# Small-head attentions as 32-row groups: score pairs, operands spread by matmul, a full-array matmul ahead of every second maxima tile

### Which function is being tuned?

```python
# B, S, D, H, DH = 2, 512, 128, 16, 8; per batch b and head h
q, k, v = source @ Wq + bq, source @ Wk + bk, source @ Wv + bv
q, k = rotate(q, by="token")      # layer 2 only, which is causal as well
q, k = rotate(q, by="head")       # layer 3 only
s = q[b, h] @ k[b, h].T / sqrt(DH)            # 512 x 512
p = exp(s - max(s, axis=-1)) / sum(...)       # softmax over the keys
att[b, h] = p @ v[b, h]
```

### What does the change do?

The projecting stage is gone; its work is done at the head of the attention stage, one batch after the other, and units go batch by batch. Layer 2's rotation is made from a second projection by weights with swapped columns; layer 3's is folded into the weights, on GpSimd, beside the norm before. Four heads are stacked in row groups of 32: high, high/low, low in 24 rows, two rows for the maximum. A 0/1 matmul spreads the parts into these groups, in place of row copies and masking. A head's maxima and scores are matmuls on its own 32 rows. Scores come in pairs, each pair in two banks, with one exponential over both. Every second maxima tile is led by a full-array bf16 matmul into the same bank, whose result is overwritten. The initial stage and the ternary stage no longer write the constant rows of the key stack, some tables are loaded later, and layer 2's weights lie in the table that is loaded during the ternary stage.

```diff
-    def project_stage(source, wq, wk, wv, bq, bk, bv, cos=None, sin=None, restore=False):
...
-    def attention_stage(scale, causal=False, guard=False):
+    def attention_stage(source, w_qkv, bq, bk, bv, turned=False, folded=False, causal=False, guard=False):
...
-        units = [(b, g) for g in range(4) for b in range(B)]
+        units = [(b, g) for b in range(B) for g in range(4)]
...
-        MX_BANKS = [0, 1, 2]
-        ST_BANKS = [3, 4, 5]
+        NS = 8
+        NT_M = QT * NJ
+        AHEAD = 3
+        MX, PVB = (4, 5, 6), 7
+        COPY, TURN, EXPAND, FLUSH, SPLIT, ROWS = 1, 2, 3, 5, 5, 6
...
+        def s_bank(item):
+            return 2 * (s_at[item] % 2)
...
+        def max_tile(u, i):
+
+            q, j = divmod(i, NJ)
+            return q, (j + 2) % NJ
...
-                    for j in range(1, 4):
-                        pool.tensor_scalar(KS[0:96, s, j, :], k_base(g)[0:96, tok], K("stack")[0:96, j:j + 1],
-                                           None, ALU.mult).then_inc(*built.up())
...
+                def expand(u):
+                    b, g = units[u]
+                    r = slice(32 * g, 32 * g + 32)
+                    s_free(("expand", u))
+                    for n in range(2):
+                        pe.wait_ge(*lo_done.at(2 * b + n + 1))
+                        to = bank[:, s_bank(("expand", u)) + n, :]
+                        pe.matmul(to, rows_of[n][0][r, :], his[n][r, tok(b)], start=True, stop=False)
+                        pe.matmul(to, rows_of[n][1][r, :], los[n][r, tok(b)], start=False, stop=True
+                                  ).then_inc(*ex_done.up())
+
+                def max_one(u, i):
+                    q, j = max_tile(u, i)
+                    if i == 0:
+                        pe.wait_ge(*stack_done.at(2 * u + 2))
+                    m_free(("max", u, i))
                     keys = (q + 1) * P if causal else S
...
+                    r = slice(32 * j, 32 * j + 32)
+                    to = m_bank(("max", u, i))
+                    if i % 2 == 0:
+                        pe.matmul(to.rearrange("p (a b) -> p a b", b=P), identb[:, :],
+                                  identb[:, :].unsqueeze(1).broadcast_to([P, QT, P]), start=True, stop=True)
+                    ins = pe.matmul(to[:, 0:keys], stacked(u, 0)[r, q * P:(q + 1) * P], stacked(u, 1)[r, 0:keys],
                                     start=True, stop=True)
...
+                def place_maxima(u):
+
+                    pe.wait_ge(*mp_done.at(u + 1))
+                    s_free(("rows", u))
+                    if u == 0:
+                        pe.wait_ge(*late_used.at(2))
+                    at = s_bank(("rows", u))
+                    pe.matmul(bank[:, at, :], ident_r, stacked(u, 0), start=True, stop=False, skip_group_check=True)
+                    for q in range(QT):
+                        ins = pe.matmul(bank[:, at, q * P:(q + 1) * P], max_flat[:, q, :], ident_r, start=False,
+                                        stop=True, skip_group_check=True)
+                    ins.then_inc(*mt_done.up())
...
+                    for a in range(2):
+                        j = 2 * jj + a
+                        r = slice(32 * j, 32 * j + 32)
+                        to = bank[:, s_bank(("scores", u, s)) + a, :]
+                        ins = pe.matmul(to[:, lo:S], stacked(u, 1)[r, kt * P:(kt + 1) * P], QM[r, u % 2, lo:S],
+                                        start=True, stop=True)
...
                 for u in range(NU):
-                    for n in range(NG):
-                        scores(u, n)
-                        if n % NJ == 1 and u * QT + n // NJ >= 1:
-                            values(*divmod(u * QT + n // NJ - 1, QT))
...
+                    for s in range(NS):
+                        scores(u, s)
+                        if s % 2 == 1 and u * QT + s // 2 >= 1:
+                            values(*divmod(u * QT + s // 2 - 1, QT))
+                        for v, i in maxima_of(u, s):
+                            max_one(v, i)
+                        if s == TURN and u >= 1:
                             turn_result(u - 1)
+                        if s == EXPAND and u + 2 < NU:
+                            expand(u + 2)
+                        if s == FLUSH and u >= 1 and flush_of(u - 1):
                             flush(u - 1)
+                        if s == ROWS and u + 1 < NU:
+                            place_maxima(u + 1)
...
-                    act.activation(probs[:, kt % 2, j, lo:S], bank[:, ST_BANKS[m % NS], lo:S], ACT.Exp, scale=scale
-                                   ).then_inc(*exp_done.up())
+                    act.activation(probs[:, kt % 2, 2 * jj:2 * jj + 2, lo:S], bank[:, at:at + 2, lo:S], ACT.Exp,
+                                   scale=scale).then_inc(*exp_done.up())
...
-                dve.wait_ge(*v_clear.at(1))
-                constant_rows(dve)
...
+    attention_stage(x_feat, W("l2_attn", 0, 384), None, None, None, turned=True, causal=True)
...
+                   beside=fold_rotation if l == 3 else None)
...
+    attention_stage(x_feat, W("l3_qkv"), C("l3_bqkv", 0), C("l3_bqkv", 1), R("l3_bv"), folded=True)
```

More of the change, by code:

```diff
@@ L84 @@
 K_AT, K_N = offsets(CONSTS)
+K0_N = sum(n for _, n in CONSTS_0)
+K1_N = sum(n for _, n in CONSTS_1)
+K2_N = sum(n for _, n in CONSTS_2)
 CAUSAL = -1.0e10
@@ L106, in shape_constants @@
     put("sel", (row == np.arange(16)) | (row == 32 + np.arange(16)))
[L107 to L108 removed]
+    head, dim = row % 32 // DH, row % DH
+    col = np.arange(P)[None, :]
+    for name, blocks in (("q_hi_rows", (0, 2)), ("q_lo_rows", (1,)), ("k_hi_rows", (0, 1)), ("k_lo_rows", (2,))):
+        put(name, sum((col == 32 * head + DH * i + dim).astype(np.float32) for i in blocks))
+    put("one_rows", (row % 32 == 24) | (row % 32 == 25))
     token = np.arange(P)
@@ L508, in _ @@
                     sp.wait_ge(*stored.at(32))
-        signals.settle()
-    def project_stage(source, wq, wk, wv, bq, bk, bv, cos=None, sin=None, restore=False):
[L517 to L591, removed]
-                    pool.memset(QM[96:128, :, :].bitcast(F32), 0.0)
-                    marked_rows(pool)
@@ new lines, in attention_stage, with tok, stacked @@
+        his, los = (parts["q_hi"], parts["k_hi"]), (parts["q_lo"], parts["k_lo"])
+        rows_of = ((turners[:, 0, :], turners[:, 1, :]), (turners[:, 2, :], turners[:, 3, :]))
+        ident_r = turners[:, 4, :]
+        sel_flat = sel[:, :, :].rearrange("p a n -> p (a n)")
+        k_all = KS[:, :, :, :].rearrange("p a b n -> p (a b) n")
+        max_flat = max_rows[:, :, :, :].rearrange("p q j r -> p q (j r)")
+        def tok(b):
+            return slice(b * S, (b + 1) * S)
+        def stacked(u, n):
+            if n == 1:
+                return k_all[:, u, :]
+            tile, at = (sel_flat, u) if u < 4 else ((gate_parts, u - 4) if u < 6 else (x_lo, u - 6))
+            return tile[:, at * S:(at + 1) * S]
@@ new lines, in attention_stage @@
+        s_items = [("expand", 0), ("expand", 1), ("rows", 0)]
+        m_items = [("max", 0, i) for i in range(NT_M)] + [("max", 1, i) for i in range(2 * AHEAD)]
+        for u in range(NU):
+            for s in range(NS):
+                s_items.append(("scores", u, s))
+                n = u * NT_M + 2 * (s + AHEAD)
+                m_items += [("max", 1 + m // NT_M, m % NT_M) for m in (n, n + 1) if 1 + m // NT_M < NU]
+                if s == TURN and u >= 1:
+                    m_items.append(("turn", u - 1))
+                if s == EXPAND and u + 2 < NU:
+                    s_items.append(("expand", u + 2))
+                if s == FLUSH and u >= 1 and flush_of(u - 1):
+                    s_items.append(("flush", u - 1))
+                if s == ROWS and u + 1 < NU:
+                    s_items.append(("rows", u + 1))
@@ new lines, in attention_stage, with m_bank, maxima_of @@
+        m_items.append(("turn", NU - 1))
+        s_items.append(("flush", NU - 1))
+        s_at = {item: i for i, item in enumerate(s_items)}
+        m_at = {item: i for i, item in enumerate(m_items)}
+        def s_bank(item):
+            return 2 * (s_at[item] % 2)
+        def m_bank(item):
+            return bank[:, MX[m_at[item] % 3], :]
+        def max_tile(u, i):
+            q, j = divmod(i, NJ)
+            return q, (j + 2) % NJ
+        def maxima_of(u, s):
+            n = u * NT_M + 2 * (s + AHEAD)
+            return [(1 + m // NT_M, m % NT_M) for m in (n, n + 1) if 1 + m // NT_M < NU]
@@ L1049, in scores, with project @@
-                def scores(u, n):
-                    kt, j = divmod(n, NJ)
-                    m = u * NG + n
-                    if n == 0:
-                        pe.wait_ge(*m_ready.at(u + 1))
-                    if m >= NS:
-                        pe.wait_ge(*exp_done.at(m - NS + 1))
-                    lo = kt * P if causal else 0
-                    st = bank[:, ST_BANKS[m % NS], :]
```

(145 more changed lines are left out.)

375 lines of the change are left out of this document (186 added, 189 removed).

### What does the profiler show before the change?

How to read it: one execution, slowest core, us unless ns; L and a number is a source line. 1 busy time by engine, 2 the same in 40 slices (tenths; PEclk the granted TensorE clock), 3 DMA queues, 4 the chain that set the end, 5 groups by cost and what they waited for, 6 DMA issues and landing times. The chain is left out here.

```text
span 1928.8 us, 21033 instructions
## 1 busy us (share of the span) xinstructions
PE 1570.0 (81%) x6971; PEld 995.0 (52%) x6971; DVE 1208.0 (63%) x2558; ACT 914.1 (47%) x1633; POOL 428.1 (22%) x362
## 2 busy tenths in 40 slices
PE   3887599985999999978846997978696967699767
PEld 2443477762444444456724555866474755344433
DVE  4664699984566666636564455547676867666344
ACT  2565377771344444323322563325565756266422
POOL 2221233320000000003212322214233422422110
PEclk8899599995999999998755897758887978699769
DMA  6000101001223332200012000001010000200000
GB/s 199 17 1 1 66 34 44 34 1 34 65 66 77 80 74 66 66 4 1 1 44 66 1 1 7 1 13 64 11 44 12 33 1 1 66 1 1 1 0 11
DMA packets 28560, 63.10 MB, mean 33 GB/s; under 512 B 6667, under 2 KB 9125, under 8 KB 27941
## 3 DMA queue, kind: packets, MB, share of 16 engines
q1 hardware_dynamic: 28021, 60.59, 11.4%
q10 hardware_dynamic: 432, 1.18, 0.3%
HBM read 26.62 MB, written 0.52 MB: 14 GB/s over the span
## 5 line engine op out<-in xcount | busy, mean ns | idle before, releaser
L1124 DVE TENSOR_REDUCE neg_max<-bank 128x1 f32<-128x512 f32 (+3 forms) x384 | 216.4, 616 | 154.6 <-PE bank L1027 89.8
L1188 ACT ACTIVATE probs<-bank 128x512 f32<-128x512 f32 (+3 forms) x384 | 192.7, 544 | 128.7 <-PE bank L1058 75.9
L1701 PE MATMUL bank<-operands,KS 128*128 128x512 f32 x768 | 224.4, 402 | 12.7 <-DVE operands L1741 12.6
L1741 DVE TENSOR_TENSOR operands<-att_feat,operands 128x512 fp32r<-128x512 f32 x256 | 223.6, 874 | 0.4
L1751 DVE TENSOR_TENSOR att_feat<-att_feat,bank 128x512 f32<-128x512 f32 x256 | 175.2, 684 | 50.5 <-ACT att_feat L1725 40.5
L1684 PE MATMUL bank<-QM,KS 128*128 128x512 f32 x512 | 206.5, 407 | 0.0
L1027 PE MATMUL bank<-KS,QM 96*128 96x512 f32 (+3 forms) x384 | 166.4, 484 | 43.4 <-ACT KS L1178 36.4
L1010 POOL TENSOR_SCALAR KS<-att_feat,consts 96x512 fp32r<-96x512 f32 x72 | 111.3, 1560 | 308.9 <-PE bank L1058 152.0
L1058 PE MATMUL bank<-QM,KS 128*128 128x512 f32 (+3 forms) x384 | 152.3, 430 | 24.3 <-ACT QM L1169 22.1
L1701 PEld LDWEIGHTS bank<-operands,KS 128*128 128x128 f32 x768 | 140.4, 189 | 57.7 <-DVE operands L1741 29.0
L1713 ACT CAST operands<-att_feat 128x512 fp32r<-128x512 f32 x256 | 156.8, 613 | 9.4 <-DVE att_feat L1751 9.4
(11 more groups left out here) (298 smaller groups left out, 2744.4 us busy)
## 6 DMA issues: line engine op xcount, KB each, us to landing
probs<-in_experts SPq DMA_DIRECT2D x32, 512.0 KB, 3.5
KS<-operands SPq DMA_DIRECT2D x96, 128.0 KB, 2.4
att_feat<-operands SPq DMA_DIRECT2D x63, 128.0 KB, 3.0
sel<-operands SPq DMA_DIRECT2D x48, 128.0 KB, 2.4
QM<-operands SPq DMA_DIRECT2D x24, 128.0 KB, 2.4
gate_parts<-operands SPq DMA_DIRECT2D x24, 128.0 KB, 2.4
weights<-in_weights SPq DMA_DIRECT2D x1, 2560.0 KB, 16.5
weights<-in_weights SPq DMA_DIRECT2D x1, 1992.0 KB, 7.7
```

Of the source, the lines that this page charges most:

```text
L1124: ins = dve.tensor_reduce(o, bank[:, MX_BANKS[n % NX], 0:keys], X_AXIS, ALU.max, negate=True)
L1188: act.activation(probs[:, kt % 2, j, lo:S], bank[:, ST_BANKS[m % NS], lo:S], ACT.Exp, scale=scale).then_inc(*exp_done.up())
L1701: ins = pe.matmul(bank[:, 6 + hf, :], weight_part(n, w)[:, fs], h_part[:, m % 4, x, :].bitcast(F32R), start=False, stop=(n == first + expe ...
L1741: dve.tensor_tensor(h_part[:, i % 4, 1, :].bitcast(F32R), h_buf[:, i % 3, :], h_part[:, i % 4, 0, :], ALU.subtract).then_inc(*lo_ok.up())
```

### How long did it take before?

| | |
|---|---|
| time, median of three | 1925.3 us |
| profiled execution, its time / span | 1930.56 / 1928.8 us |
| granted TensorE clock, mean | 0.856 |
| TensorE matmul busy | 1570.0 us (81%) |
| VectorE busy | 1208.0 us (63%) |
| ScalarE busy | 914.1 us (47%) |
| GpSimd busy | 428.1 us (22%) |
| maxima reductions, L1124 | 384, 216.4 us |
| exponentials, L1188 | 384, 192.7 us |
| score matmuls, L1058 | 384, 152.3 us |
| maxima matmuls, L1027 | 384, 166.4 us |
| value matmuls, L1073 | 768 records, 95.1 us |
| key masking on GpSimd, L1010 | 72, 111.3 us |

### What was expected?

It took the order and number of passes through TensorE to bound the unmasked attention loop, VectorE next. 1925 - 34 - 30 - 6 = 1855, leaning to 1860 us for less slack with alternating bank pairs; range 1815 to 1910.

### What happened to the run time?

New time over old: 1.034, so slower.

The changed kernel took 1985.99 us, the median of four runs (1980.41 to 1990.33), against 1922.95 us before (four runs): a ratio of 1.034, 95% interval 1.028 to 1.041. It is slower by 63 us.

The account below looks back on a forecast made before the run.

Parts of the forecast that it names:

- In the causal stage the leaders cost what the pairs save: 0: Causal attention stage (122 us, 15.3 a unit): full-array leaders were to cost what paired score matmuls save, a change of 0.
- It ends slower if the 32-row tiles let the granted clock fall, leaders or not: Attention units: clock falls from 0.98 to half, TensorE's 12 us a unit become 24, about 2050 us; chance of slower 0.12.
- Row groups overlap, so that a score pair costs about one matmul: Score matmuls on TensorE: row groups taken to overlap like column groups, whose four value matmuls pass in about 1.07 us.
- the other rival, row groups that run one by one: Matmuls on 32-row groups: no overlap, bringing the kernel only to some 1900 us; no chance of its own given.
- A unit about 13.7 us in the unmasked stages, 17 us less in each: Two attentions without causal mask: TensorE needs 12 us, a unit about 13.7 instead of 15.9; 34 us less in two.
- 30 us less ahead of the units: Work ahead of the units in the attention stages: 8 us less in the first, 7 in the second, 15 in the third.
- Constant rows and a smaller first load, 6 us: Start and ternary stage: constant rows no longer written, with a smaller first load, give some 6 us.

### Why was the prediction wrong?

**The main cause.** The changed kernel is 63 us slower because its causal attention stage takes 266.9 us where the old one took 163.5; the other changed stages gained. In that stage every 32-row maxima tile and every 32-row score pair is followed by mask matmuls on the full array. Going from one form to the other and back costs time: a 512-column tile with its mask took 0.59 us at the full clock where the old kernel's 96-row tile with the same mask took 0.36, and 0.94 instead of 0.66 at the lower clock. It also keeps tiles of different row groups from running side by side. And the granted clock stayed at 0.51 through 228 us of units, where the old kernel's rose to full after 33 us. With the masks on 32 rows, as many and in the same places, the stage took 139.1 us with the clock at 1.00 in its units; that is the number that shows it. With only the order changed, so that two maxima tiles stand together and their masks behind them, it took 176.2 us and the kernel 1894.75 us, faster than before.

The Trainium skill, "TensorEngine Tiling (Array Packing)", section Tiling Modes, says that "changing tiling mode (not just tile) drains the TensorE". It gives no price. The trace agrees that a change costs time, with 1.18 us for two tiles and their masks at the full clock against 0.36 us where no mode changes; that figure holds the lost overlap as well.

How much was form and how much clock: two tiles of 512 columns and their masks take 1.88 us in the changed kernel at the lower clock, 1.18 at the full one, and 0.36 with the masks on 32 rows. So of the 1.52 us between, 0.82 is the changes of form with the overlap that they prevent, and 0.70 the clock. For whole units the traces allow a comparison at the same lower clock: from the first exponential of the stage to the first copy of its result, the old kernel took 25.7 us and the changed one 34.3, 8.6 more, while a unit grew by 17.4 us in all (13.9 to 31.3). By that, about half of the loss is the work itself and half the clock. This is an estimate, since no run held the clock up with all changes in place.

**"In the causal stage the leaders cost what the pairs save: 0."** This is the step that failed, by 103 us. It balanced the numbers of passes and did not name the masks, which leaves them at the price of the old kernel, where a mask matmul followed a 96-row tile after 0.32 us and the next matmul came 0.04 later. Behind a 32-row tile it was 0.43 and 0.16 (full clock). The leaders did cost something, about 0.54 us each at the lower clock: without them the stage took 236.0 us, 31 less. But that is still 72 above the old one. With three times as many leaders it took 275.6.

**"It ends slower if the 32-row tiles let the granted clock fall, leaders or not", with 2050 us and a chance of 0.12.** The mechanism named was half right. The clock did fall through one stage of three. 32-row tiles alone did it where no full-array leader stood among them: without leaders the unmasked stages ran at 0.51 with a unit at 21.9 us. But with the leaders in, 32-row tiles kept the full clock, also in the causal stage once the masks were left out (1.00). What the risk lacked was the alternation of the two forms, which kept the clock at 0.51 in spite of the leaders and made a unit 31.3 us, not 24. Its price was also too low by its own terms: 24 us in each of the 24 units, where they took 15.9 and 15.3 before, would be 200 us more, so with the 36 us saved elsewhere about 2090 us, not 2050.

**"Row groups overlap, so that a score pair costs about one matmul."** Right. In the unmasked stages a leader starts, 0.32 us later two score matmuls and the maxima tiles start together on four row groups, and the next leader comes 0.43 us after that. In the causal stage the overlap is gone for the maxima tiles, which have a mask between them: there the other rival, row groups that run one by one, is what happened.

**"A unit about 13.7 us in the unmasked stages, 17 us less in each."** It takes 15.3 to 16.1 at the full clock (15.9 to 16.1 before). In the 15.3, four rounds of two score pairs are 3.03 us each, 12.1 together, and the expanding, placing and turning matmuls take the other 3.2. A leader costs 0.32 us where 512 columns need 0.23, and the last of the four maxima tiles of a round waits 0.34 us for a bank that VectorE holds. The first units of layer 0's stage also ran at a clock of 0.52 for 26.6 us, where the old kernel was at the full clock from 59 us on, 3 us into its units. That was in part luck: in the run that put a leader ahead of every tile and score pair of the causal stage, the same code of layer 0 reached the full clock earlier and its stage took 145.9 us instead of 152.5. The units of layer 0 gained about 3 us and those of layer 3 about 9, not 34 together.

**"30 us less ahead of the units."** Layer 0: 32.8 to 26.6 us, 6 less for 8. Layer 3: 41.1 to 27.2, 14 for 15. Layer 2: 38.8 before and after, nothing for 7; its head now holds twice the q and k projections and, as before, masked maxima tiles, here with leaders and changes of form, which may have eaten what the row copies gave back (not tried). In all 20.

**"Constant rows and a smaller first load, 6 us."** Right. The ternary stage alone lost 6.5, and the first stage starts 1.3 earlier.

Left open: why the unchanged cross-attention behind the causal stage took 91.5 us instead of 103.6 (its clock was higher, 0.80 against 0.68), and how the clock is decided when the trace counts TensorE as busy all the time at either level. The runs show that fewer changes of form and more full-array work each raise it, but not by what rule.

### What carries over to other kernels?

Count the changes between row-group and full-array matmuls, not only the matmuls: collect the full-array ones (masks, transposes, leaders) behind several tiles, or give them the rows of the group that they follow, where the work allows it (the masks on 32 rows covered only a quarter of the rows here, so how to mask in full that way is not shown). If a stage made of small tiles needs full-array matmuls for its clock, test each stage by itself; here the same leaders saved 33 us in an unmasked stage and were wasted in the masked one until its order was mended. When the clock may take either level, price every stage at both and write both down.

### What did the runs show of the hardware?

- A busy TensorE can be at either clock: 200 of 200 us busy at a clock of 0.52 in the changed kernel's causal units, 80 of 80 us busy at 1.00 with the masks paired. The Trainium skill, "TensorE: Matmul & The Clock Gate", Part 1, says that the gate goes by how busy the engine has been recently; the busy time that the profile counts does not tell the two apart, so the measurement decides what can be read from it.
- Taking full-array work away raised the clock where it also took away changes of form: 32 mask matmuls a unit put on 32 rows, 0.51 to 1.00. Adding full-array leaders, 16 more a unit, brought it to only 0.66.
- The full-array mask behind a 32-row tile costs 0.23 us more than behind a 96-row one at the full clock (0.59 against 0.36 us for 512 columns and the mask), and 0.27 more at the lower, there for tiles of 128 to 512 columns alike.
- Without full-array leaders, row groups alone did not hold the full clock: 0.51 over 100 us of an unmasked stage that has 1.00 with them, with TensorE busy for 93 of the 100.
- Four 32-row matmuls of 512 columns on four row groups, into four banks, pass in 0.43 us at the full clock, where one alone between changes of form passes in the same 0.43 us.
